# Rows of layer 3's heads through DRAM, and attention vectors of later layers made inside the first graph's layer 0

## The chip, the cores and the metric

The kernel runs on one core of a Trainium2 chip. The metric is device time in microseconds (us) of one execution, taken as the median of several. A core has engines that run side by side and each take their own instructions strictly in order: TensorE (PE, with PEld for the loading of its weights), VectorE (DVE), ScalarE (ACT), GpSimd (POOL) and SyncE (SP). They wait for each other by semaphores. In this kernel every DMA is issued from SP's queue.

## The reference, cut to what matters

16 graphs of 512 nodes and 256 features pass through four layers, each with a residual and a normalisation. Layers 0, 2 and 3 attend over the graph; layer 3 has four heads, an output head over their concatenation, and a small feed-forward part.

```python
def _gat_heads(x, adj, W, a):                       # layer 3: four heads, then one more
    Wh = jnp.einsum('bnf,hfo->bhno', x, W)
    f1 = jnp.einsum('bhno,ho->bhn', Wh, a[:, :O])
    f2 = jnp.einsum('bhno,ho->bhn', Wh, a[:, O:])
    e = f1[:, :, :, None] + f2[:, :, None, :]
    e = jnp.where(e > 0, e, LEAKY_ALPHA * e)
    e = jnp.where(adj[None, None] > 0, e, NEG_INF)
    attn = jax.nn.softmax(e, axis=-1)
    return jnp.einsum('bhnm,bhmo->bhno', attn, Wh)
...
x = _layernorm(x + _L0_gnn_ref(x, adj, ...), axis=-1)   # one head
x = _layernorm(x + _L1_gnn_ref(x, adj, ...), axis=-1)   # eight heads of scaled products
x = _layernorm(x + _L2_gnn_ref(x, adj, ...), axis=-1)   # one head
x = _layernorm(x + _L3_gnn_ref(x, adj, ...), axis=-1)   # four heads, output head, feed-forward
```

The two terms f1 and f2 of a node come out of the same product as Wh: the attention vectors are first multiplied into the weights (W times a), and the two columns that result stand behind the weights' own columns.

## The kernel before, in words

Work on a graph is cut into a front half ("f": layers 0, 1, 2) and a back half ("b": layer 3). While the front of graph t+1 runs, the back of graph t runs beside it; the last stages of the back from the index `CUT` on (before: the second feed-forward product and the normalisations) are left for the next round as the "end" ("e"). So there are 17 rounds that do work: the first has only a front, fifteen have both halves, the last has only a back, and a bare end follows. In each round every engine goes through a list written out by hand in `TURNS`: "2f 1b" means two steps of the front, then one of the back. A step that waits holds everything behind it on its engine. PSUM is three rings of banks: "s" (four banks) and "f" (two) for the front, "b" (two) for the back; PE may fill a bank only when its last content has been drained.

One head h of layer 3 goes like this (names are stages; the numbers behind them in the text are the head, "wh0" is stage wh of head 0):

- wh: PE makes Wh and its two terms, a bank for each of four tiles of nodes (L416); ACT and DVE copy them by turns to `whb` (L621, L803).
- fbc: f2 must lie as a row over all 128 partitions. PE turns each tile's column of `whb`, broadcast to 128 columns, into a bank (four transposes, L353); ACT reads the bank and makes leaky(f1 + f2) with the node's f1 as bias (`leaky`, L646, four tiles), DVE adds the mask and takes the maximum (L814).
- exp on ACT with row sums (L654); DVE takes the sums' reciprocals into `RZb` (L843); ptrans: PE turns the probabilities (L353), ACT and DVE copy them to `ptb`.
- zbc: PE turns the columns of reciprocal sums into a row in a bank (four transposes), ACT copies it to `rzbb` (L621).
- attn: PE makes the output, nodes along the free dimension, in two banks (L462); DVE multiplies with `rzbb` into `pre` (L892), then ELU. wh of head h+2 follows.

At the start SP issues all loads in one go (L294 to L307). PE waits until nine of them have landed, the four transposed weights among them (`s_early`, L328), makes all attention vectors of layers 0, 2 and 3 (L338 to L347), and waits for ACT's four copies of them into the weights (L350, L612 to L616) before its first round. DVE waits for them too (L799).

Of the kernel before, what the change touches and what calls it, by code (L numbers as in the profile page):

```python
# [60 lines left out]
CUT = STAGES["b"].index(("w2", 4))  # L61
# [8 lines left out]

def jobs_of(half, stage, h):
# [5 lines left out]
    if stage == "zbc":  # L77
        return [("zbc", h, 1)]
# [4 lines left out]
    banks = {"xpose": 2, "fbc": 1, "ptrans": T, "hattn": 1, "qk": 2 * K, "v": 2, "oproj": 2, "w1": 2, "w2": 2}  # L83
# [74 lines left out]
def graph_layers(nc, x, adj, w, out):  # L158
    ctx = ExitStack()
    with ctx:  # L160
# [36 lines left out]
        rzbb = sb("rzbb", [P, N])  # L197
# [14 lines left out]

        s_early = sem("first_weights_loaded")
        s_w = sem("weights_loaded")
# [6 lines left out]
        sloped = {"f": Count(sem("f_sloped"), 2 * (T - 1)), "b": Count(sem("b_sloped"), B_HEADS * (T - 1))}  # L221
# [7 lines left out]
        spread = Count(sem("spread"), K)  # L229
        ex_done = Count(sem("ex_done"), B_HEADS)  # L230
# [10 lines left out]
        def probs_at(half, h):  # L241

            return T * h if half == "b" else 0 if h == 0 else T + ROUNDS * HG

# [46 lines left out]
        def _(sp):  # L291
            zf = Z["f"][:, :, :, :].rearrange("p a t n -> p (a t n)")
            zb = Z["b"][:, :, :, :].rearrange("p a t n -> p (a t n)")
            sp.dma_start(x_in[:, :, :], x[0]).then_inc(x_loaded.sem, 16)  # L294
            sp.dma_start(zb[:, 0:T * N].bitcast(I32), adj).then_inc(s_adj, 16)
            loads = [(A0, "a0"), (A2, "a2"), (A3, "a3"), (A4, "a4"), (zf[:, 0:256], "w0t"), (zf[:, 256:768], "w2t"),
                     (zf[:, T * N:2 * T * N], "w3t"), (zb[:, T * N:2 * T * N], "w4t"),
                     (W0, "w0"), (BQK, "bqk"), (WQ, "wq"), (WK, "wk"), (WV, "wv"), (BV, "bv"), (WO, "wo"), (BO, "bo"),
                     (W2, "w2"), (W3, "w3"), (W4, "w4"), (FF1, "f1"), (B1, "b1"), (FF2, "f2"), (B2, "b2"),
                     (GAMMA, "gamma"), (BETA, "beta")]  # L300
            assert len(loads) == N_LOADS
            for dst, name in loads:
# [3 lines left out]
                early = name[0] == "a" or name.endswith("t") or name == "w0"  # L306
                sp.dma_start(dst, w[name]).then_inc(s_early if early else s_w, 16)  # L307

            def steps(half, b, stages):
                for stage, h in stages:  # L310
# [5 lines left out]
                    if (half, stage) == ("b", "store"):  # L316
                        sp.wait_ge(normed["b"].sem, normed["b"].at(b, 2 * T))
                        sp.dma_start(out[b], ob[:, :, :]).then_inc(stored.sem, 16)
                        yield

# [6 lines left out]
        def _(pe):  # L327
            pe.wait_ge(s_early, 16 * N_EARLY)  # L328
            pe.wait_ge(s_id, 3)
            zf = Z["f"][:, :, :, :].rearrange("p a t n -> p (a t n)")  # L330
            zb = Z["b"][:, :, :, :].rearrange("p a t n -> p (a t n)")
            w0t, w2t = zf[:, 0:256], zf[:, 256:768].rearrange("p (o f) -> p o f", o=K)
            w3t = zf[:, T * N:2 * T * N].rearrange("p (h o f) -> p h o f", h=H3, o=K)
            w4t = zb[:, T * N:2 * T * N].rearrange("p (o f) -> p o f", o=K)
            wa = rings["s"].bank[3]
            for k in range(K):
                fs = slice(k * P, (k + 1) * P)
                pe.matmul(wa[:, 2 * k:2 * k + 2], w0t[:, fs], A0[:, :], start=True, stop=True)  # L338
                for o in range(K):
                    pe.matmul(wa[:, 4 + 2 * k:6 + 2 * k], w2t[:, o, fs], A2[:, o, :], start=o == 0, stop=o == K - 1)  # L340
                for h in range(H3):
                    c = 8 + 8 * k + 2 * h
                    for o in range(K):
                        pe.matmul(wa[:, c:c + 2], w3t[:, h, o, fs], A3[:, o, h, :], start=o == 0, stop=o == K - 1)
            for k in range(H3 * K):
                for o in range(K):
                    last = pe.matmul(wa[:, 24 + 2 * k:26 + 2 * k], w4t[:, o, k * P:(k + 1) * P], A4[:, o, :],  # L347
                                     start=o == 0, stop=o == K - 1)
            last.then_inc(s_wa, 1)
# [46 lines left out]
            def wh(half, h, b):  # L396
# [4 lines left out]
                elif half == "f" or h == 0:  # L401
                    turned = ring(half, "xpose")
                    for k in range(K):
                        drained(turned, turned.at(b, "xpose", 2 if h == 9 else 0, k))
# [680 lines left out]
```

## Time and profile before

| | us |
|---|---|
| median of 3 executions | 2936.56 (2934.47 to 2939.07) |
| the profiled execution, its own time | 2933.98 |
| span in its trace | 2932.2 |
| PE busy | 2656.8 (91%) |
| DVE busy | 1749.5 (60%) |
| ACT busy | 1547.9 (53%) |
| POOL busy | 246.2 (8%) |

The page's chain that ended last lies 75% on PE, 15% on DVE, 6% on ACT. PE's matmuls are pipelined, so a busy time overlaps with the next instruction's start; what an instruction costs PE's queue is better read as the distance between two starts in the timeline. The DMA engines are used in the first 27 us and hardly after.

### The profile page before, as it was taken

What the parts mean: (1) busy time and instruction counts of PE and PEld (TensorE: products, weight loads), DVE (VectorE), ACT (ScalarE), POOL (GpSimd) and SP (SyncE); (2) the same over time, 40 slices, a digit from 0 to 9 for tenths busy, and PEclk for the clock granted to TensorE, in tenths of its full rate; (3) what the DMA queues carried; (4) which work ended last, traced back from release to release, by engine and by line L of the source; (5) the groups of instructions that cost most, each with busy time, mean ns of one, the idle gap of its engine ahead of it and who ended that gap; (6) DMA issues with size and microseconds to landing.
All of it is one profiled execution on the core that took longest, in us unless ns stands there. A gap on an engine that the chain in (4) does not pass through costs nothing.

```text
span 2932.2 us, 38124 instructions
## 1 busy us (share of the span) xinstructions
PE 2656.8 (91%) x13708; PEld 1843.1 (63%) x13708; DVE 1749.5 (60%) x4465; ACT 1547.9 (53%) x3493; POOL 246.2 (8%) x183
## 2 busy tenths in 40 slices
PE   6779899898989989899998989989898998989886
PEld 5455766666576666666666575766657666666644
DVE  1546665756756566665656666575675656667542
ACT  1447374554736546483654737455473654648341
POOL 0010100101010010101101010010101001010000
PEclk8889999999999999999999999999999999999997
DMA  3000000000000000000000000000000000000000
GB/s 127 1 8 1 8 8 1 15 1 15 1 1 15 1 15 1 15 1 1 15 1 15 1 8 8 1 15 1 15 1 1 15 1 15 1 8 1 1 8 7
DMA packets 10583, 27.49 MB, mean 9 GB/s; under 512 B 1696, under 2 KB 5024, under 8 KB 10016
## 3 DMA queue, kind: packets, MB, share of 16 engines
q1 hardware_dynamic: 10400, 25.05, 2.4%
q8 instruction: 114, 1.87, 0.3%
q14 instruction: 69, 0.57, 0.1%
HBM read 16.66 MB, written 8.39 MB: 9 GB/s over the span
## 4 chain that ended last, share of the span: by engine, by line
PE 75%; DVE 15%; ACT 6%; issue 4%; DMA 0%; POOL 0%; SPq 0%; DVEq 0%; ACTq 0%; POOLq 0%
PE b_ring L462 14%; PE b_ring L416 12%; PE f_ring L353 9%; PE s_ring L451 7%; PE b_ring L353 6%; PE s_ring L478 4%; PE b_ring L451 4%; PE s_ring L505 4%; PE s_ring L545 4%; PE s_ring L556 4%; PE s_ring L416 3%; DVE Zf L831 3%; PE b_ring L556 2%; PE b_ring L529 2%; ACT Zb L646 1%
## 5 line engine op out<-in xcount | busy, mean ns | idle before, releaser
L462 PE MATMUL b_ring<-ptb,whb 128*128 128x512 f32 x1024 | 464.1, 596 | 6.0 <-DVE ptb L803 6.0
L353 PE MATMUL f_ring<-ident,Zf 128*128 128x128 f32 x2560 | 395.5, 291 | 78.3 <-ACT Zf L654 60.4
L353 PEld LDWEIGHTS f_ring<-ident,Zf 128*128 128x128 f32 x2560 | 310.6, 148 | 225.6 <-issue 96.1
L663 ACT ACTIVATE Zf<-Zf,GQ 128x512 f32<-128x512 f32 x512 | 368.3, 721 | 42.8 <-DVE GQ L831 42.1
L831 DVE CUSTOM_DVE_ANT_0 Zf<-s_ring,mask 128x512 f32<-128x512 f32 x512 | 338.9, 682 | 75.5 <-PE s_ring L478 75.5
L621 ACT ACTIVATE whb<-b_ring 128x258 f32<-128x258 f32 x160 | 61.4, 384 | 517.3 <-PE b_ring L416 517.3
L462 PEld LDWEIGHTS b_ring<-ptb,whb 128*128 128x128 f32 x1024 | 184.8, 190 | 208.6 <-issue 206.3
L416 PE MATMUL b_ring<-W,xtb 128*128 128x258 f32 x1024 | 271.2, 396 | 34.9 <-DVE whb L803 10.7
L803 DVE COPY ptf<-f_ring 128x512 f32<-128x512 f32 x288 | 198.6, 690 | 143.7 <-PE f_ring L353 139.8
L621 ACT ACTIVATE ptf<-f_ring 128x512 f32<-128x512 f32 x352 | 204.8, 591 | 108.1 <-PE f_ring L353 107.4
L416 PEld LDWEIGHTS b_ring<-W,xtb 128*128 128x128 f32 x1024 | 183.4, 193 | 117.6 <-issue 49.4
L814 DVE CUSTOM_DVE_ANT_0 Zb<-Zb,mask 128x512 f32<-128x512 f32 x320 | 215.9, 709 | 38.1 <-ACT Zb L646 37.3
L416 PE MATMUL b_ring<-W,ht 128*128 128x258 f32 x1024 | 232.7, 385 | 3.9 <-DVE ht L865 3.9
L654 ACT ACTIVATE Zb<-Zb,Gb 128x512 f32<-128x512 f32 x320 | 230.0, 730 | 8.3 <-DVE Gb L814 8.3
L451 PE MATMUL s_ring<-whf,ptf 128*128 128x256 f32 (+1 forms) x1024 | 207.4, 369 | 26.6 <-issue 13.3
L416 PEld LDWEIGHTS b_ring<-W,ht 128*128 128x128 f32 x1024 | 194.5, 191 | 46.5 <-DVE ht L865 17.3
L646 ACT ACTIVATE Zb<-b_ring,whb 128x512 f32<-128x512 f32 x320 | 199.1, 691 | 38.6 <-PE b_ring L353 38.6
L451 PEld LDWEIGHTS s_ring<-whf,ptf 128*128 128x128 f32 x1024 | 181.9, 229 | 48.4 <-issue 19.2
L803 DVE COPY whb<-b_ring 128x258 f32<-128x258 f32 x160 | 67.3, 421 | 217.0 <-PE b_ring L416 217.0
L353 PE MATMUL b_ring<-ident,Zb 128*128 128x128 f32 x1280 | 182.0, 277 | 10.9 <-ACT ptb L621 4.2
L353 PEld LDWEIGHTS b_ring<-ident,Zb 128*128 128x128 f32 x1280 | 146.3, 141 | 55.2 <-issue 38.2
L621 ACT ACTIVATE ptb<-b_ring 128x512 f32<-128x512 f32 x240 | 136.0, 596 | 37.6 <-PE b_ring L353 37.5
(110 smaller groups left out, 3705.6 us busy)
## 6 DMA issues: line engine op xcount, KB each, us to landing
x_in<-x_dram SPq DMA_DIRECT2D x16, 512.0 KB, 3.5
out_dram<-ob SPq DMA_DIRECT2D x16, 512.0 KB, 2.6
W<-w_dram SPq DMA_DIRECT2D x2, 1024.0 KB, 11.1
Zb<-adj_dram SPq DMA_DIRECT2D x1, 1024.0 KB, 5.7
Zf<-w3t_dram SPq DMA_DIRECT2D x1, 1024.0 KB, 6.9
Zb<-w4t_dram SPq DMA_DIRECT2D x1, 1024.0 KB, 8.6
FF<-f_dram SPq DMA_DIRECT2D x2, 256.0 KB, 8.0
Zf<-w2t_dram SPq DMA_DIRECT2D x1, 256.0 KB, 4.8
```

The costliest lines, as they stand in the source:

```text
L353: return pe.transpose(r.ps(job)[:, col:col + width], src, ident[:, :])
L416: last = pe.matmul(r.ps(job)[:, t % per * n:(t % per + 1) * n], src[:, k, t * P:(t + 1) * P], wt, start=k == 0, stop=k == tiles - 1)
L451: last = pe.matmul(r.ps(job)[:, t % per * n:(t % per + 1) * n], pt(half, h)[:, j, t * P:(t + 1) * P], whs[:, j, 0:n], start=j == 0, stop=j ...
L462: last = pe.matmul(r.ps(job)[:, :], whb[:, h % 2, j, k * P:(k + 1) * P], pt(half, h)[:, j, :], start=j == 0, stop=j == T - 1)
L556: last = pe.matmul(r.ps(job)[:, t % 2 * D:(t % 2 + 1) * D], src[:, k, t * P:(t + 1) * P], weights[:, k, :], start=k == 0, stop=k == K - 1)
L621: act.activation(dst, src, ACT.Copy).then_inc(r.drained(job), 1)
L646: act.activation(z[:, t, :], r.ps(job)[:, :], ACT.Prelu, bias=whs[:, t, n:n + 1], alpha=slope(half, h)).then_inc(done, 1)
L654: act.activation(z[:, t, :], z[:, t, :], ACT.Exp, bias=G[half][:, which(half, h), t:t + 1], scale=-1.0, accum_out=ZS[half][:, which(half, ...
L663: act.activation(z, z, ACT.Exp, bias=GQ[:, q % 2, g:g + 1], scale=-1.0, accum_out=zs1[:, t, HG * m + g:HG * m + g + 1]).then_inc(probs["f" ...
L803: dve.tensor_copy(dst, src).then_inc(r.drained(job), 1)
L814: dve.tensor_tensor_reduce(z[:, t, :], z[:, t, :], mask[:, t, :], -1.0, 3e38, ALU.add, ALU.min, G[half][:, which(half, h), t:t + 1]).then_ ...
L831: dve.tensor_tensor_reduce(zround(q)[:, g, :], r.ps(job)[:, :], mask[:, t, :], -SCALE, 3e38, ALU.add, ALU.min, GQ[:, q % 2, g:g + 1]).then ...
```

## The change

Four things. (1) For the four heads of layer 3, not for its output head, fbc and zbc leave PE: SP writes the column of terms (512 numbers of 4 bytes, four per partition) to DRAM, waits until it is there, and loads it back as one row broadcast to 128 partitions (`f2b`, two buffers; `rzbb` for the reciprocal sums). ACT's `leaky` reads `f2b` instead of a PSUM bank, DVE's multiplication reads `rzbb` as the load left it, and ACT's copy of it is gone. SP's list gets 16 more steps in each round. (2) At the start PE waits for three loads only (w0t, a0, w0), makes layer 0's attention vector, and begins; the vectors of layer 3 are made behind fbc of the first graph's layer 0, those of layer 2 and the output head behind its attn. The transposed weights lie in other buffers, and the loads are reordered. (3) `CUT` lies before the first feed-forward product. (4) `TURNS` is written anew for all engines.

```diff
-CUT = STAGES["b"].index(("w2", 4))
+CUT = STAGES["b"].index(("w1", 4))
+def by_tensor(half, h):
+    return half == "f" or h == H3
...
     "sp": "1e 7b 1f 9b",
     "pe": "2e 2f 1e 3f 1e 1b 2f 1b 3f 5b 2f 1b 5f 1b 1f 2b 1f 2b 1f 1b 4f 2b 1f 1b 3f ..."
...
+        f2b, rzbb = sb("f2b", [P, 2, N]), sb("rzbb", [P, N])
+        f2_rows = nc.dram_tensor("f2_rows", (B, H3, T, P), F32, kind="Internal").ap()
+        rz_rows = nc.dram_tensor("rz_rows", (B, H3, T, P), F32, kind="Internal").ap()
...
+            loads = [(pre[:, 0:256], "w0t"), (A0, "a0"), (W0, "w0"), (zb[:, 0:T * N].bitcast(I32), "adj"),
+                     (A2, "a2"), (A3, "a3"), (A4, "a4"), (hts[:, 0:T * N], "w3t"), (pre[:, 256:768], "w2t"),
+                     (hts[:, T * N:2 * T * N], "w4t"),
...
+            def term_row(h, b):
+                nodes = rings["b"]
+                for t in range(T - nodes.size, T):
+                    job = nodes.at(b, "wh", h, t)
+                    sp.wait_ge(nodes.drained(job), nodes.count(job))
+                sp.dma_start(f2_rows[b, h].rearrange("t p -> p t"), whb[:, h % 2, :, D + 1],
+                             allow_slow_non_contiguous=True).then_inc(f2_out.sem, 16)
+                yield
+                sp.wait_ge(f2_out.sem, f2_out.at(b, 16 * (h + 1)))
...
+                sp.dma_start(f2b[:, h % 2, :], f2_rows[b, h:h + 1].rearrange("h t p -> h (t p)")
+                             .broadcast_to([P, N])).then_inc(f2_row.sem, 16)
+                yield
...
+            def sums_row(h, b):
+                sp.wait_ge(recips["b"].sem, recips["b"].at(b, h + 1))
+                sp.dma_start(rz_rows[b, h].rearrange("t p -> p t"), RZ["b"][:, h % 2, :], ...)
+                yield
+                sp.wait_ge(rz_out.sem, rz_out.at(b, 16 * (h + 1)))
...
+                sp.dma_start(rzbb[:, :], rz_rows[b, h:h + 1].rearrange("h t p -> h (t p)")
+                             .broadcast_to([P, N])).then_inc(rz_row.sem, 16)
+                yield
...
                 last.then_inc(r.full(job), 1)                      # fbc on PE
+                if (half, h, b) == ("f", 0, 0):
+                    attention_weights_3()
...
                             last.then_inc(r.full(job), 1)          # attn on PE, layer 0
+                            if (half, h, b) == ("f", 0, 0) and t == T - 1:
+                                attention_weights_24()
...
+                    else:                                          # leaky on ACT, heads 0 to 3
+                        row, done = f2b[:, h % 2, :], sloped[half].sem
+                        if t == 0:
+                            act.wait_ge(f2_row.sem, f2_row.at(b, 16 * (h + 1)))
...
-                    spread = rings["b"].at(b, "zbc", h)
-                    dve.wait_ge(rings["b"].drained(spread), rings["b"].count(spread))
+                    dve.wait_ge(rz_row.sem, rz_row.at(b, 16 * (h + 1)))
```

With the steps' names put in, the new list has on SP, in one round: the store of the last graph; out and row of the terms of head 0, of head 1, of the sums of head 0; out of the terms of head 2; the load of the next x; row of the terms of head 2; sums 1; terms 3; sums 2; sums 3. On PE around head 0: attn of layer 0, wh0 (four), one of wh1, xpose1 (two), one of wh1, qk (four), half of v, one of wh1, half of v, the last of wh1, ptrans0. On ACT there: xpose1, a tile of leaky, a copy of qk, a tile, a copy of qk, two tiles, then the copies of wh1, then exp0. Behind wh2 on PE: turn, ptrans1, scores, turn, ptrans1, turn, ptrans1, turn, ptrans1, turn, scores, half of attn1, two turns; on ACT there: exp and copy of the fourth turn, the four tiles of leaky of head 2, one exp, and a copy.

## Rows read from the trace of the kernel before

**Rows 1.** Busy time by stretch: a steady graph, its eight rounds, the last graph.
```profile
core 0: us, PE busy (x) PEld busy (x) DVE busy (x) ACT busy (x) POOL busy (x), PEclk, DMA share, GB/s
531.20:705.20 174.00, 162.81 (x854) 113.09 (x853) 109.28 (x280) 96.45 (x218) 15.44 (x11) 0.97 0.02 7
...
385.80:459.90 74.10, 72.31 (x392) 43.26 (x393) 52.49 (x129) 58.25 (x137) 1.22 (x2) 1.00 0.00 1
...
2794.00:2932.20 138.20, 100.10 (x365) 64.38 (x363) 48.22 (x115) 47.18 (x96) 4.53 (x3) 0.87 0.01 4
```

**Rows 2.** Groups by line and shape, whole span: busy us, mean ns, idle before.
```profile
L353 PE MATMUL b_ring<-ident,whb 128*128 128x128 f32 x320 | 52.2, 278 | 3.6 <-DVE whb L803 3.3 <-DVE ptb L803 0.4
L353 PE MATMUL b_ring<-ident,RZb 128*128 128x128 f32 x256 | 41.1, 284 | 9.6 <-DVE RZb L843 9.5
L621 ACT ACTIVATE rzbb<-b_ring 128x512 f32<-128x512 f32 x64 | 37.9, 591 | 15.9 <-PE b_ring L353 15.9
```

**Rows 3.** Timeline of PE within a steady graph: start, us, instructions merged, [idle before].
```profile
409.41 0.60 PE L353 MATMUL f_ring<-ident,Zf 128*128 128x128 f32 x4
409.85 0.60 PE L353 MATMUL b_ring<-ident,whb 128*128 128x128 f32 x4
410.35 3.67 PE L462 MATMUL b_ring<-ptb,whb 128*128 128x512 f32 x8
413.86 1.04 PE L353 MATMUL f_ring<-ident,Zf 128*128 128x128 f32 x8
414.83 1.14 PE L478 MATMUL s_ring<-qkt 32*128 32x512 f32 x8
415.90 3.70 PE L462 MATMUL b_ring<-ptb,whb 128*128 128x512 f32 x8
```

**Rows 4.** Timeline at the start: loads, attention vectors, layer 0 of the first graph.
```profile
5.54 0.62 SPq L307 DMA_DIRECT2D W<-w_dram  x1
...
23.79 6.95 PEld L347 LDWEIGHTS s_ring<-A,Zb 128*128 128x128 f32 x32
...
31.31 1.97 PE L353 MATMUL f_ring<-ident,x_in 128*128 128x128 f32 x8 [0.48 <-ACT W L616]
...
42.31 1.97 PE L353 MATMUL f_ring<-ident,Zf 128*128 128x128 f32 x8 [3.28 <-ACT Zf L654]
...
59.64 1.97 PE L353 MATMUL f_ring<-ident,xf 128*128 128x128 f32 x8 [5.88 <-DVE xf L940]
```

**Rows 5.** DMA issues by line: KB each, us to landing (whole span).
```profile
x_in<-x_dram SPq DMA_DIRECT2D x16, 512.0 KB, 3.5
out_dram<-ob SPq DMA_DIRECT2D x16, 512.0 KB, 2.6
Zf<-w0t_dram SPq DMA_DIRECT2D x1, 128.0 KB, 4.5
```

**Rows 6.** DMA in the first 40 us: GB/s by slice; packets, MB, share of 16 engines.
```profile
GB/s 0 33 209 406 426 410 170 335 426 426 418 426 398 338 406 378 364 349 348 347 350 358 357 367 352 347 56 0 0 0 0 0 0 0 0 0 0 0 0 16
...
q1 hardware_dynamic: 5936, 8.80, 63.0%
```

**Rows 7.** Timeline of PE where layer 3 begins in a steady graph.
```profile
541.52 1.10 PE L353 MATMUL f_ring<-ident,xf 128*128 128x128 f32 x8 [0.15 <-DVE xf L940]
543.09 1.14 PE L416 MATMUL b_ring<-W,xtb 128*128 128x258 f32 x4 [0.47 <-ACT Zb L646]
544.07 1.88 PE L545 MATMUL s_ring<-xtf,WQ 128*128 128x512 f32 x4
545.78 1.88 PE L545 MATMUL s_ring<-xtf,WK 128*128 128x512 f32 x4
```

**Rows 8.** Timeline of DVE in the same place.
```profile
540.09 1.38 DVE L940 TENSOR_SCALAR xf<-yf,MVf,RSf 128x256 f32<-128x256 f32 x4
```

**Rows 9.** Timeline of DVE and ACT in the last graph, head 0 of layer 3.
```profile
2797.30 0.43 DVE L803 COPY whb<-b_ring 128x258 f32<-128x258 f32 x1 [2.56 <-PE b_ring L416]
...
2798.23 2.42 ACT L646 ACTIVATE Zb<-b_ring,whb 128x512 f32<-128x512 f32 x4 [1.80 <-PE b_ring L353]
```

More of the change, by code:

```diff
@@ L77, in jobs_of @@
     if stage == "zbc":
-        return [("zbc", h, 1)]
+        return [("zbc", h, 1)] if half == "f" else []
+    if stage == "fbc":
+        return [("fbc", h, 1)] if by_tensor(half, h) else []
     if stage == "wh":
@@ L319, in steps @@
                         yield
+                    if (half, stage) == ("b", "wh") and h < H3:
+                        yield from term_row(h, b)
+                    if (half, stage) == ("b", "zbc"):
+                        yield from sums_row(h, b)
             for t in range(-1, B + 1):
@@ L345, in _ @@
[L345 to L349, printed above, removed]
-            pe.wait_ge(s_wa, 5)
+            hts = ht[:, :, :].rearrange("p k n -> p (k n)")
+            w0t, w2t = pre[:, 0:256], pre[:, 256:768].rearrange("p (o f) -> p o f", o=K)
+            w3t = hts[:, 0:T * N].rearrange("p (h o f) -> p h o f", h=H3, o=K)
@@ new lines, in _, with attention_weights_3 @@
+            w4t = hts[:, T * N:2 * T * N].rearrange("p (o f) -> p o f", o=K)
+            wa, wa2 = rings["b"].bank[0], rings["b"].bank[1]
+            for k in range(K):
+                last = pe.matmul(wa[:, 2 * k:2 * k + 2], w0t[:, k * P:(k + 1) * P], A0[:, :], start=True, stop=True)
+            last.then_inc(s_wa, 1)
+            def attention_weights_3():
+                pe.wait_ge(s_turned, 16 * N_TURNED)
+                for k in range(K):
+                    for h in range(H3):
+                        c = 8 * k + 2 * h
+                        for o in range(K):
+                            last = pe.matmul(wa[:, c:c + 2], w3t[:, h, o, k * P:(k + 1) * P], A3[:, o, h, :],
+                                             start=o == 0, stop=o == K - 1)
+                last.then_inc(s_wa, 1)
@@ new lines, in attention_weights_24 @@
+            def attention_weights_24():
+                for k in range(K):
+                    for o in range(K):
+                        pe.matmul(wa2[:, 2 * k:2 * k + 2], w2t[:, o, k * P:(k + 1) * P], A2[:, o, :],
+                                  start=o == 0, stop=o == K - 1)
+                for k in range(H3 * K):
+                    for o in range(K):
+                        last = pe.matmul(wa2[:, 4 + 2 * k:6 + 2 * k], w4t[:, o, k * P:(k + 1) * P], A4[:, o, :],
+                                         start=o == 0, stop=o == K - 1)
+                last.then_inc(s_wa, 1)
@@ L371, in xpose @@
                     src = xf
+                    if not later(b):
+                        pe.wait_ge(s_wa, 7)
                     pe.wait_ge(normed["f"].sem, normed["f"].at(b, 3 * T))
@@ L404, in wh @@
                         drained(turned, turned.at(b, "xpose", 2 if h == 9 else 0, k))
+                if half == "f" and not later(b):
+                    pe.wait_ge(s_wa, 2 if h == 0 else 7)
                 n = projected(half, h)[1] + 2
@@ L565, in steps @@
                         yield from xpose(half, h, b)
-                    elif stage == "fbc":
+                    elif stage == "fbc" and by_tensor(half, h):
                         yield from fbc(half, h, b)
@@ L628, in leaky @@
                 banks = 2 if (half, h) == ("f", 0) else T
-                z, job = zbuf(half, h), r.at(b, "fbc", h)
+                z = zbuf(half, h)
                 if half == "b" and h >= 2:
@@ L642, in leaky @@
                     act.wait_ge(nodes.drained(node), nodes.count(node))
[L643 to L646 removed]
+                    if by_tensor(half, h):
+                        job = r.at(b, "fbc", h)
+                        row = r.ps(job)[:, :]
+                        done = r.drained(job) if t == T - 1 else sloped[half].sem
+                        if t == 0:
+                            act.wait_ge(r.full(job), r.count(job))
+                    else:
+                        row, done = f2b[:, h % 2, :], sloped[half].sem
+                        if t == 0:
+                            act.wait_ge(f2_row.sem, f2_row.at(b, 16 * (h + 1)))
+                    act.activation(z[:, t, :], row, ACT.Prelu, bias=whs[:, t, n:n + 1],
                                    alpha=slope(half, h)).then_inc(done, 1)
@@ L806, in maxima @@
             def maxima(half, h, b):
-                r, z, i = ring(half, "fbc"), zbuf(half, h), head_index(half, h)
+                r, z = ring(half, "fbc"), zbuf(half, h)
                 for t in range(T):
-                    if t == T - 1:
+                    if t == T - 1 and by_tensor(half, h):
                         job = r.at(b, "fbc", h)
```

103 lines of the change are left out of this document (51 added, 52 removed), and 21 rows, old and new, of the table TURNS.

## The prediction

> **What bounds the kernel now.** I read the table of busy times by stretch first. A steady graph takes 174.0 us and PE is busy in 162.8 of them; within the eight attention rounds of layer 1, where the heads of layer 3 run beside them, it is 72.3 of 74.1, ACT 58.3, DVE 52.5 [rows 1]. There the sum of PE's instructions is the time, and an instruction less on PE is time gained until ACT or DVE comes last. Only the last graph, a back half with nothing beside it, is bound by latency: PE is busy in 100 of 138 us [rows 1]. The first 31 us are loads and attention vectors [rows 4]. So I cost three stretches apart: start, fifteen steady graphs, last graph. The groups by line [rows 2] give the counts of what goes, and the timeline [rows 3] what one costs PE's queue; the busy sums of [rows 2] overlap with their neighbours and would say too much.
>
> **Start: a gain of 17.3 us.** Before, PE's first transpose of x comes at 31.31, behind nine loads and all vectors [rows 4]. After, three loads lead. w0 is issued fourth instead of eleventh; the eleventh went out at 5.54 [rows 4], so the fourth does at about 2.0. A load of 128 KB in the crowd took 4.5 [rows 5]: it lands at about 6.5. Layer 0's vector is two matmuls, four instructions, at 6.95/32 = 0.22 us each [rows 4]: x goes in at 7.4, 23.9 earlier. Bounds: 5.5, if w0 lands as fast as a lone store does (2.6 [rows 5]), and 9, if the crowd behind it slows it. But the other vectors come back inside layer 0: 32 instructions (7.0 us) behind fbc, where PE idles 3.28 us today, and 40 (8.7 us) behind attn, where it idles 5.88 [rows 4]. They overflow by 3.7 and 2.9. 23.9 - 6.6 = 17.3. Fbc ends 7.7 after the first transpose (42.31 - 3.28 - 31.31 [rows 4]), so at 15; the 4 MB issued up to then are through by 14 (the first fourteen slices of [rows 6] add up to 4.4 MB): no wait for them. DVE's and ACT's waits for all vectors move to later places and hold nothing. With the bounds of the landing and of the overflow (none, if normalisation is late): 15 to 23.
>
> **Steady graph: what PE loses.** Seven of the eight groups of four transposes matter. A group costs the queue 0.44 to 0.50 from start to start [rows 3]; I take 0.44. Zbc's wait for the reciprocals, 9.5 us over 16 graphs, is 0.6 a graph [rows 2]. 7 x 0.44 + 0.6 = 3.7. The eighth, fbc of head 0, brings nothing of itself: xpose1 behind it waits for DVE's normalisation (0.15 left today [rows 7]), so its 0.44 becomes idle time. But today's 0.47 wait of wh1 for the bank that leaky 0 reads goes [rows 7]. PE is the bound by 72.3 of 74.1, but ACT has only 16 us of slack there and the order is rigid; I count 0.8 of the 3.7, between half (every second gap is refilled by another wait) and all: 2.9 + 0.47 = 3.4 (bounds 2.3 to 4.2). ACT loses four copies of 0.59 [rows 2], which helps to keep it behind. `leaky` reads SBUF instead of PSUM; no row shows that form, and the exponential from SBUF and the leaky from PSUM take nearly the same, so I put it at nothing, within 0.05 either way for each of 16 a graph, on an engine with slack. Moving `CUT` changes no sum: PE's order of w1 after attn of layer 2 is the same.
>
> **Steady graph: what the DMAs cost.** A row needs two DMAs in sequence. Neither form is in the trace. Nearest rows: a 512-KB store lands in 2.6, a load in 3.5 [rows 5]. At the 426 GB/s reached in [rows 6] 512 KB take 1.2, so 1.4 and 2.3 are left as latency. The write has 512 pieces of 4 bytes, 32 on each of 16 engines. The 5936 packets of the start took 63% of 16 x 40 us [rows 6], 0.068 us each, at 1.5 KB each: 32 of them 2.2. So 1.4 (free) to 3.6; I take 3.0, nearer to the row that counts packets. The load, 256 KB, is 2.3 + 0.6 = 2.9, from 2.3 to 4.4 (128 reads of the same 2 KB are shown nowhere). With SP's wake-ups L = 5.9 us from column to row, bounds 3.7 to 8.2.
>
> A page of the Trainium skill speaks against this write: "DMA: Bandwidth & Descriptors", "Rules for kernel authors", says that a strided last dimension lowers to one descriptor per element and should be rearranged; its load side has contiguous runs. By that rule the write would cost what the packets do, 3.6, L would be 6.5, and the gain of a steady graph 0.6 us smaller, the time 2890; no row here has such a write.
>
> How much of L is hidden I read from PE's new order. *Head 0.* The terms are out of PSUM when DVE has ended norm and the last copy: 540.09 + 1.38 [rows 8] + 0.43 [rows 9] = 541.9 on the trace's clock. ACT waits for the row, and behind it stand two copies of qk and then the first copy of wh1, six pieces of about 0.6 (four take 2.42 [rows 9]) and 0.4: 4.0. PE needs that copy's bank at the third of wh1: xpose1 from 541.5, 0.87 + 0.98, four of qk at 1.71 [rows 7], and half of v, as many columns as one of qk, so at about 551.9. L may be 551.9 - 0.2 - 4.0 - 541.9 = 5.8 before PE stops; beyond that it loses one for one. *Heads 2 and 3.* Behind wh2 PE has seven groups of 0.44 and one of scores, 1.07 [rows 3], so with a copy of 0.6 it is 4.7 us until ACT stands at leaky. What ACT then holds back (its four tiles and an exponential, 3.1) PE wants after scores, half of attn1 (3.5 [rows 3]) and three groups, 5.9 less a copy and wake-ups: some 2 us to spare, and about 6.5 of L are covered. Heads 1 and 3 are like it. *Sums.* They are wanted by DVE when attn's first bank is full, after ptrans, turns and 3.5 of attn itself, 8 us and more; but SP takes them in order behind the row of the next terms, which costs up to 3 us of it; DVE may wait some tenths, and turns behind it a little. SP's old steps, store and x load, have nothing waiting for them at once; the x load may slow the row of head 2 by a us. I put down 0.1 for head 0 and 0.5 for the rest. Net 3.4 - 0.6 = 2.8 a graph, 42 us over 15.
>
> **Last graph: a loss of 4.** Nothing covers L. Today leaky of head 0 starts 0.5 after the copy (2797.73 to 2798.23 [rows 9]); then 5.9 after: +5.4. Seven groups of 0.44 go, -3.1; the rows of heads 2 and 3 and the last sums cost perhaps 1.7. Bounds 1 to 8.
>
> **Sum.** -17.3 - 42 + 4 = -55 against the profiled execution's own 2933.98: 2879. The median of the runs shown stands 2.6 above that: 2881.
>
> **Rivals.**
> (a) *All of PE's saving arrives, and the start is short:* L under 5.8, 4.2 a graph, start 21: -21 - 63 + 2 = -82, 2855. For it: PE at 98% in the rounds. Against: ACT's 58 of 74, and head 0's terms.
> (b) *The rounds are held by the chain scores, maximum, exponential, turn instead:* half the saving, half of 3.7 plus 0.47 less 0.6 = 1.7 a graph: -17.3 - 25 + 4 = -38, 2898. For it: ACT holds front and back pieces in one rigid order. Against: PE's idle time there is 1.8 us in all [rows 1].
> (c) *The round trip is the new bound, slower than before:* at L = 8.2 head 0 loses 2.4 and heads 2 and 3 1.7 each, 5.8 in all against 3.4 gained; 15 x 2.4 = +36, last graph +6, start -17: +25, 2962. It is slower from L of about 7.7 on. For it: ACT is in order and holds copies of qk behind the row; the small write is unmeasured. Against: that L is the upper end of both DMAs at once.
> (d) *L of about 7.5, gain at the start eaten by the graphs:* within 0.2%, 2935.
>
> **Chances.** Forecast 0.44, (a) 0.20, (b) 0.18, (d) 0.06, (c) 0.12. A measurement of this kernel tells about 0.2% from no change. Faster 0.82, same 0.06, slower 0.12. The range goes from (a)'s better side, 2846, to 2931, between (b) and (d), which leaves (c), (d) and a little of (a) out.
>
> **What would show it.** No transposes of `RZb`, and 64 instead of 320 of `whb` columns; first transpose of x at 7 to 8 us, xpose1 of the first graph near 42; 171 us a steady graph; landing of the two new DMAs 3.0 and 2.9; PE's wait for ACT at the third of wh1 near zero; head 0 of the last graph 5 us later behind its copy. Wrong it would be if L is over 7, if ACT's wait for `f2b` shows up before qk's copies, or if PE's idle time grows by what its busy time loses.

## The result, and the profile after

The changed kernel takes 3788.25 us (3775.41 to 3798.97 in 4 runs) beside 2936.07 (2934.47 to 2939.07) before: 1.290 times as long, with a 95% interval of 1.286 to 1.294. The forecast was 2881. The profiled execution took 3791.3, its span is 3789.1, 857 more than before.

The page of the changed kernel begins with the busy times by engine; further down stand the shares of the chain that ended last, by engine and then by line.

```profile
PE 2755.3 (73%) x13196; PEld 1867.9 (49%) x13196; DVE 1726.6 (46%) x4465; ACT 1534.0 (40%) x3429; POOL 240.3 (6%) x183
...
DMA 42%; PE 36%; DVE 13%; ACT 4%; issue 3%; POOL 1%; SPq 0%; DVEq 0%; ACTq 0%; POOLq 0%
DMA rz_rows<-RZb 16%; DMA f_rows<-whb 16%; PE b_ring L495 11%; DMA rzbb<-rz_rows 7%; PE f_ring L426 4%; PE s_ring L633 4%; DMA f2b<-f_rows 3%; PE b_ring L530 3%; PE s_ring L530 3%; PE s_ring L495 3%; PE s_ring L559 2%; PE b_ring L426 2%; PE s_ring L586 2%; DVE Zf L920 2%; DVE ht L954 1%
```

The chain lay three quarters on PE before; now 42% of it are transfers. PE's instructions went as the change says: no transposes of `RZb` are left, and 64 of `whb` where [rows 2] had 320. The four transfers of a head, the load of x and the store, from the list of DMA issues (KB each, median us from issue to landing; [rows 5] is the view of before):

```profile
f2b<-f_rows SPq DMA_DIRECT2D x64, 256.0 KB, 4.9
rzbb<-rz_rows SPq DMA_DIRECT2D x64, 256.0 KB, 4.8
x_in<-x_dram SPq DMA_DIRECT2D x16, 512.0 KB, 13.0
out_dram<-ob SPq DMA_DIRECT2D x16, 512.0 KB, 2.6
...
f_rows<-whb SPq DMA_DIRECT2D x64, 2.0 KB, 8.9
rz_rows<-RZb SPq DMA_DIRECT2D x64, 2.0 KB, 10.7
```

A write of 2 KB takes 8.9 or 10.7 us and the load behind it 4.9 or 4.8, so a row takes 13.8 and 15.5. The store of 512 KB still lands in 2.6: what is slow is not the path to DRAM but this kind of write. The load of x, issued right behind the third write of terms, now takes 13.0 instead of 3.5.

A stretch of about one steady graph (its stores went out at 624.34 and 852.32), in the same columns as [rows 1], and the waits (us in all, times, longest):

```profile
624.30:853.00 228.70, 170.19 (x827) 116.28 (x826) 108.34 (x281) 95.73 (x214) 15.56 (x12) 0.87 0.11 14
```

```profile
ACT Zb L736 <- DMA f2b<-f_rows: 645.3, 64, 16.5
DVE pre L980 <- DMA rzbb<-rz_rows: 352.4, 61, 12.3
```

From store to store the thirteen graphs behind the first store took 228.2 us each in the mean, instead of 174.0. ACT waits for all 64 rows of terms, 10 us each, DVE for 61 of 64 rows of sums. PE has less to do and is busy for longer, 170.2 instead of 162.8: the granted clock of this stretch is 0.87 of 2.4 GHz where it was 0.97. From 671.50 to 684.00 it was 0.50, the lower of its two levels (1.2 GHz); PE had been idle for 3.50 us before that, and for 8.05 us within it (the timeline below). From 688.00 on, with PE at work again, it was 1.00.

The chain of one steady graph shows how the transfers lie (start, us, what):

```profile
631.97 8.41 DMA f_rows<-whb
640.39 5.12 DMA f2b<-f_rows
645.62 0.72 ACT Zb L736
646.34 0.58 ACT qkt L795
646.96 3.64 PE s_ring L633 x8
...
654.61 8.69 DMA f_rows<-whb
663.31 0.32 SPq L349
663.68 11.28 DMA rz_rows<-RZb
674.98 5.03 DMA rzbb<-rz_rows
680.03 0.70 DVE pre L980
680.78 2.09 PE b_ring L495 x4
...
690.32 9.72 DMA f_rows<-whb
700.06 0.32 SPq L349
700.43 10.41 DMA rz_rows<-RZb
710.86 4.75 DMA rzbb<-rz_rows
```

It is a loop that turns once a head. The write of the next head's terms (654.61) must land before SP can issue the row (L349) and, behind it in its list, the sums' write (663.68). When that and its row have landed, DVE can empty attn's bank (680.03), PE can make the next wh (680.78), and the next terms go out (690.32). Three landings in series, 25 of the loop's 35.7 us. The same idle time as PE sees it, in the timeline of the same stretch ([rows 7] is the place in the kernel before):

```profile
646.96 3.64 PE L633 MATMUL s_ring<-WV,xtf 128*128 128x256 f32 x8 [6.33 <-ACT qkt L795]
...
671.61 1.11 PE L426 MATMUL f_ring<-ident,Zf 128*128 128x128 f32 x4 [3.50 <-ACT Zf L755]
680.78 2.09 PE L495 MATMUL b_ring<-W,xtb 128*128 128x258 f32 x4 [8.05 <-DVE pre L980]
```

The start, in contrast, came out better than forecast ([rows 4] has the lines of before):

```profile
6.83 1.95 PE L426 MATMUL f_ring<-ident,x_in 128*128 128x128 f32 x8
...
16.42 4.59 PE L410 MATMUL b_ring<-A,ht 128*128 128x2 f32 x32
...
30.87 0.95 PE L417 MATMUL b_ring<-A,pre 128*128 128x2 f32 x8
31.68 3.71 PE L421 MATMUL b_ring<-A,ht 128*128 128x2 f32 x32
36.92 1.97 PE L426 MATMUL f_ring<-ident,xf 128*128 128x128 f32 x8 [1.52 <-DVE xf L1028]
```

Xpose1 of the first graph stands at 36.92 instead of 59.64: 22.7 gained. So the 857 us are: first store 38.4 later (395.8 against 357.4, start included), fourteen graphs at +54.1 (758), last graph about +61.

### The profile page after: what moved, and what is told of

It reads as the page before. It is cut to its first block, busy times and chain, and to the rows that moved or that the text cites. A ratio compares the mean times of both kernels' runs of the same rounds, so it can differ in the third digit from the quotient of the medians.

```text
span 3789.1 us, 37355 instructions
## 1 busy us (share of the span) xinstructions
PE 2755.3 (73%) x13196; PEld 1867.9 (49%) x13196; DVE 1726.6 (46%) x4465; ACT 1534.0 (40%) x3429; POOL 240.3 (6%) x183
## 2 busy tenths in 40 slices
DMA packets 96597, 61.26 MB, mean 16 GB/s; under 512 B 71328, under 2 KB 74656, under 8 KB 96032
## 4 chain that ended last, share of the span: by engine, by line
DMA 42%; PE 36%; DVE 13%; ACT 4%; issue 3%; POOL 1%; SPq 0%; DVEq 0%; ACTq 0%; POOLq 0%
DMA rz_rows<-RZb 16%; DMA f_rows<-whb 16%; PE b_ring L495 11%; DMA rzbb<-rz_rows 7%; PE f_ring L426 4%; PE s_ring L633 4%; DMA f2b<-f_rows 3%; PE b_ring L530 3%; PE s_ring L530 3%; PE s_ring L495 3%; PE s_ring L559 2%; PE b_ring L426 2%; PE s_ring L586 2%; DVE Zf L920 2%; DVE ht L954 1%
## 5 line engine op out<-in xcount | busy, mean ns | idle before, releaser
L426 PE MATMUL f_ring<-ident,Zf 128*128 128x128 f32 x2560 | 413.8, 295 | 295.4 <-ACT Zf L755 238.1
L543 PE MATMUL b_ring<-ptb,whb 128*128 128x512 f32 x1024 | 482.2, 618 | 3.3 <-DVE ptb L892 3.3
L495 PE MATMUL b_ring<-W,xtb 128*128 128x258 f32 x1024 | 287.5, 416 | 193.6 <-DVE pre L980 148.3
L736 ACT ACTIVATE Zb<-f2b,whb 128x512 f32<-128x512 f32 x256 | 166.7, 711 | 645.3 <-DMA f2b<-f_rows 645.3
L426 PE MATMUL b_ring<-ident,Zb 128*128 128x128 f32 x1280 | 205.7, 295 | 220.7 <-DVE pre L980 198.1
L495 PE MATMUL b_ring<-W,ht 128*128 128x258 f32 x1024 | 264.6, 422 | 80.8 <-DVE ht L954 80.8
L495 PEld LDWEIGHTS b_ring<-W,xtb 128*128 128x128 f32 x1024 | 198.6, 208 | 247.0 <-DVE pre L980 158.3
L495 PEld LDWEIGHTS b_ring<-W,ht 128*128 128x128 f32 x1024 | 216.0, 214 | 135.0 <-DVE ht L954 95.3
L980 DVE TENSOR_TENSOR pre<-b_ring,rzbb 128x512 f32<-128x512 f32 x128 | 84.3, 687 | 359.4 <-DMA rzbb<-rz_rows 352.4
L744 ACT ACTIVATE Zb<-Zb,Gb 128x512 f32<-128x512 f32 x320 | 226.5, 714 | 11.3 <-DVE Gb L903 11.3
L812 ACT ACTIVATE ex<-pre 128x1024 f32<-128x1024 f32 x80 | 84.1, 1051 | 270.6 <-DVE pre L980 237.5
```

The costliest lines, as they stand in the source:

```text
L426: return pe.transpose(r.ps(job)[:, col:col + width], src, ident[:, :])
L495: last = pe.matmul(r.ps(job)[:, t % per * n:(t % per + 1) * n], src[:, k, t * P:(t + 1) * P], wt, start=k == 0, stop=k == tiles - 1)
L543: last = pe.matmul(r.ps(job)[:, :], whb[:, h % 2, j, k * P:(k + 1) * P], pt(half, h)[:, j, :], start=j == 0, stop=j == T - 1)
L736: act.activation(z[:, t, :], row, ACT.Prelu, bias=whs[:, t, n:n + 1], alpha=slope(half, h)).then_inc(done, 1)
L744: act.activation(z[:, t, :], z[:, t, :], ACT.Exp, bias=G[half][:, which(half, h), t:t + 1], scale=-1.0, accum_out=ZS[half][:, which(half, ...
```

## The experiments

They ask three things in turn: which part loses, what makes the writes slow, and whether the loss can be had back. "Kernel before" always means runs beside it on the same chip, 2933.8 to 2936.2. A time without an interval is that of one execution.

**Only the start.** The kernel before with part (2) of the change alone: loads reordered, vectors within layer 0; turns and `CUT` of before.

```diff
+            loads = [(pre[:, 0:256], "w0t"), (A0, "a0"), (W0, "w0"), (zb[:, 0:T * N].bitcast(I32), "adj"),
...
+                if (half, h, b) == ("f", 0, 0):
+                    attention_weights_3()
 def by_tensor(half, h):
-    return half == "f" or h == H3
+    return True
```

> Only the start of the change: loads reordered, PE begins after three of them, later layers' attention vectors inside the first graph's layer 0; fbc and zbc of the heads stay on PE, CUT and the turns are those of before. Theory (the start's gain stands by itself): in the changed kernel the second transpose stage of the first graph came at 36.9 us instead of 59.6, so 2936 - 22.7 = 2913 us (2908 to 2920). Rival (the gain is lost later in the first front round, which has waits of its own): 2930 or more.

Measured: 2913.63 us, 0.9916 of before (0.9899 to 0.9932). Its steady graph is 174.1 as before, xpose1 of the first graph stands at 37.44. The start is worth the 22 us that the trace of the changed kernel shows, and nothing of the loss is there. In the profiled execution, the slowest of the four at 2918.02, 16.6 of it were left at the first store. No kernel that computes everything was clearly faster.

**Without the small writes.** The changed kernel, but the rows come from x.

```diff
-                sp.dma_start(f2_rows[b, h].rearrange("t p -> p t"), whb[:, h % 2, :, D + 1],
...
-                sp.wait_ge(f2_out.sem, f2_out.at(b, 16 * (h + 1)))
-                sp.dma_start(f2b[:, h % 2, :], f2_rows[b, h:h + 1].rearrange("h t p -> h (t p)")
+                sp.dma_start(f2b[:, h % 2, :], x[b, 0:1, 0:2, :].rearrange("h t p -> h (t p)")
```

> The changed kernel without the two small writes to DRAM of each head: both rows are loaded from the input x instead, the terms' row as one row broadcast to 128 partitions, the sums' row as 128 different rows of the same size (so terms and sums are wrong numbers; the waits for what made them stay). Theory (the writes and what stands behind them on SP are the whole loss; a row that takes 5 us is covered by PE's order): about 2936 - 23 - 15 x 2.9 = 2870 us (2850 to 2895), PE busy in over 90%. Rival (the new order, or the load alone, costs too): over 2913. On the load: if 4.9 us come from 128 reads of the same 2 KB, the sums' row lands in about 3.0 and the terms' row in 4.9; if not, both in 4.9.

Measured: 2855.62, a steady graph 170.4. The rows land in 3.4 (one row for all partitions) and 2.7 (128 different rows), faster than either of the two cases that were expected; ACT waits for them 44 us in all instead of 645, the chain has 0% on transfers and 73% on PE. So the new order is sound, PE's saving is real, and the writes, with what they do to the loads behind them, are the whole loss of 3788.25 - 2855.62 = 932.6 us.

**Rows in node order.** The rows stand in DRAM node by node, the four tiles side by side, so that the sums' write has 128 pieces of 16 bytes; those of terms stay 512 of 4, since `whb`'s column is strided. ACT and DVE read the row with a step of 16 bytes.

```diff
-        rz_rows = nc.dram_tensor("rz_rows", (B, H3, T, P), F32, kind="Internal").ap()
+        rz_rows = nc.dram_tensor("rz_rows", (B, H3, P, T), F32, kind="Internal").ap()
-                        row, done = f2b[:, h % 2, :], sloped[half].sem
+                        row, done = f2b[:, h % 2, :].rearrange("q (p t) -> q t p", t=T), sloped[half].sem
```

> The changed kernel with the rows kept in DRAM in the order node within tile first, tile second, so that a partition's four numbers lie together there; ACT and DVE read the loaded row with a stride. The sums' write is then 128 pieces of 16 bytes on both sides, the terms' write still has 512 pieces of 4 bytes on its SBUF side. Theory (time goes by the number of pieces, 0.23 us for each of an engine's 32): sums' write lands in 3 to 5 us instead of 10.7, terms' write stays at 8.9; 22 us less a graph, about 3460 us. Rival (scattered addresses in DRAM are what is slow): both land in 3 to 5, about 3110 us. Rival (a small write to DRAM takes 9 us anyway): both as before, about 3790.

Measured: 3391.22. The sums' write lands in 1.4 where it goes alone (4.3 in the median, most being issued right behind a row's load); the terms' write is still 7.3. About as expected: pieces of 16 bytes cure a write.

**Sums ahead of terms on SP.** SP issues the sums' write (the first `next(sums)`) before it waits for the next terms' write and loads their row (`next(terms)`).

```diff
-                        yield from sums_row(h, b)
+                        sums = sums_row(h, b)
+                        next(sums)
+                        yield
+                        if h + 1 < H3:
+                            next(terms)
+                            yield
+                        next(sums)
+                        yield
```

> The changed kernel with SP's steps in another order: the sums' write of head h is issued before SP waits for the terms' write of head h+1, so the two writes are in flight together. Theory (SP's single queue puts the two writes of neighbouring heads one behind the other in the chain that sets the time): about 9 us less for three heads of a graph, 15 x 27 = 400 less, about 3380 us (3300 to 3500). Rival (the latency of one row alone, not the order on SP, sets the time): over 3700.

Measured: 3686.68, a miss: 102 better where 408 were expected. DVE's wait for sums falls from 352 to 134 us, ACT's for terms rises from 645 to 737, and the chain by line now runs over the terms' transfers:

```profile
DMA f_rows<-whb 18%; PE b_ring L509 11%; DMA f2b<-f_rows 10%; PE f_ring L440 5%; DMA rz_rows<-RZb 4%; PE s_ring L647 4%; PE s_ring L544 3%; PE b_ring L544 3%; PE s_ring L509 3%; DVE Zf L934 2%; PE s_ring L573 2%; ACT Zb L750 2%; PE b_ring L
```

The two transfers of terms have 28% of the span, where in the changed kernel the two writes had 32%. So two loops of nearly equal length seem to have run side by side, and taking SP's order out of one shows the other; this is read from the chain and was not tested by itself. The order on SP alone is worth 102 us; the rest stays as long as the transfers do.

**Both writes in pieces of 16 bytes.** Node order, and DVE gathers the terms' column first.

```diff
+        fcol = sb("fcol", [P, 2, T])
+                                dve.tensor_copy(fcol[:, h % 2, :], whs[:, :, n + 1]).then_inc(gathered.sem, 1)
-                sp.dma_start(f2_rows[b, h].rearrange("t p -> p t"), whb[:, h % 2, :, D + 1],
...
+                sp.dma_start(f2_rows[b, h], fcol[:, h % 2, :]).then_inc(f2_out.sem, 16)
```

> As the kernel with the rows in node order, and DVE first gathers a head's column of terms into a tile of four numbers per partition (one copy of about 0.2 us), so that the terms' write too is 128 pieces of 16 bytes. Both consumers still read the row with a stride (leaky 1.20 us instead of 0.71, the multiplication 1.07 instead of 0.69, as measured before). Theory (time goes by pieces, and the new order covers about 5.8 us): terms' write lands in about 1.5 us, row in 4.5, so L = 6.2; with ACT's four strided pieces 2.0 us longer PE stops some 2.4 at head 0 and 1 to 2 at the other heads: about 6 us a graph more than without writes, 2940 us (2880 to 2990). Rival (SP's order, or any round trip behind the same queue, costs by itself): over 3200.

Measured: 3030.99, between theory and rival, and outside the theory's range. The terms' write is 1.4 now. Three groups by line show a price on the other side (busy us, mean ns, idle before):

```profile
L735 ACT ACTIVATE Zb<-f2b,whb 128x512 f32<-128x512 f32 x256 | 294.8, 1214 | 133.2 <-DMA f2b<-f_rows 133.2
L979 DVE TENSOR_TENSOR pre<-b_ring,rzbb 128x512 f32<-128x512 f32 x128 | 137.3, 1085 | 44.5 <-PE b_ring L541 39.3 <-DMA rzbb<-rz_rows 4.9
L1056 DVE COPY fcol<-whb 128x4 f32<-128x4 f32 x64 | 38.4, 601 | 6.1 <-issue 0.4
```

In the changed kernel `leaky` takes 711 ns and the multiplication 687. 16 x 0.50 on ACT, 8 x 0.40 and 4 x 0.60 on DVE are 13.6 us more work a graph; its steady graph is 181.7, 11.3 longer than without writes. How the 11.3 split was not measured.

The 601 ns of the gather are a mean of two kinds: 170 ns in the median, 2.03 us at head 0 (start, us; head 0 and head 2 of one graph):

```profile
721.05 2.35 POOL L853 TENSOR_TENSOR yf<-xf,BO 128x1024 f32<-128x1024 f32 x1 [1.50 <-DVE xf L1029]
721.39 2.03 DVE L1056 COPY fcol<-whb 128x4 f32<-128x4 f32 x1
...
762.77 0.17 DVE L1056 COPY fcol<-whb 128x4 f32<-128x4 f32 x1
```

The long one begins while an addition of GpSimd runs and ends with it (723.42 and 723.40), in this graph as in six others. It holds head 0's terms back by 1.9 us, SP issuing their write at 723.45, and PE then idles 2.11 us for a bank of wh1 (735.06), to which the longer `leaky` adds. Why DVE ends with GpSimd was not tried.

**The start, and the sums alone by DMA.** The kernel of "Only the start" with zbc off PE too, its row in the 16-byte form.

```diff
-        return [("zbc", h, 1)]
+        return [("zbc", h, 1)] if half == "f" else []
```

> The start of the change, and of the rows only the reciprocal sums, with 16-byte pieces in node order; terms stay on PE as before, so SP's queue holds nothing else; the turns are those of before without zbc. Theory: in the order of before the row is wanted 8 to 12 us after the reciprocals, the round trip is 1.4 + 4.5, so all of it is covered; PE loses four groups of 0.44 and 0.6 of waits a graph, of which 0.8 count: 2913.6 - 15 x 1.9 = 2885 us (2870 to 2900). Rival (DVE's strided multiplication, 0.38 us longer eight times a graph, or the row's landing take it back): 2908 or more.

Measured: 2914.84, 0.9931 of before (0.9914 to 0.9947): nothing gained or lost against the start alone. DVE waits 4.8 us in all for the rows, so the round trip is hidden, and the multiplication takes 1090 ns. The rival's time was right; that the longer multiplication takes the gain back is its reading, and was not tested by itself.

**Fewer pieces.** Rows from x again; the waits stay, for shorter writes: 128 pieces of 4 bytes for terms, 256 for sums, at the same places in DRAM.

```diff
-                sp.dma_start(f2_rows[b, h].rearrange("t p -> p t"), whb[:, h % 2, :, D + 1],
+                sp.dma_start(f2_rows[b, h, 0:1].rearrange("t p -> p t"), whb[:, h % 2, 0:1, D + 1],
```

> As the kernel whose rows come from the input x, but the small writes are issued and waited for again, shorter: the terms' write with one tile's column only (128 pieces of 4 bytes), the sums' write with two tiles (256 pieces of 4 bytes scattered in DRAM). The rest of the terms and sums is not written. Theory (a base of 1.4 us and 0.23 us for each piece of an engine): terms' write 3.2 us, sums' write 5.0 alone, up to 2 more behind a row's load; total about 2900 us (2870 to 2990). Rival (4 bytes at scattered addresses cost a fixed 7 to 9 us, whatever their number): both over 7, total over 3400.

Measured: 3429.05, the rival's side. Landings of the two writes, terms and then sums:

```profile
DMA to landing us min/median/max: 6.4/7.2/10.2
...
DMA to landing us min/median/max: 6.7/7.9/10.1
```

128 pieces take 6.4 at the least, 256 take 6.7, 512 in the changed kernel 8.2. So the number of pieces is not it, and a theory "fixed price of writes of 4 bytes" was left, against one that I had not thought of: that neighbours hold each other up.

**The same pieces, apart from each other.** As the last, but terms 512 bytes apart in DRAM, and sums as 128 pieces of 8 bytes, 16 bytes apart.

```diff
-                sp.dma_start(f2_rows[b, h, 0:1].rearrange("t p -> p t"), whb[:, h % 2, 0:1, D + 1],
+                sp.dma_start(f2_rows[b, h, :, 0:1], whb[:, h % 2, 0:1, D + 1],
```

> As in the kernel with fewer pieces, the rows are loaded from x (so the terms and sums that layer 3 uses are wrong numbers: the round trip's content is left out), and the waits for two short writes stay. Terms: 128 pieces of 4 bytes, as there, but each 512 bytes from the next in DRAM. Sums: 128 pieces of 8 bytes, 16 bytes apart. Theory 'size': a piece of 4 bytes is slow wherever it goes: terms land in 6.4 at the least and 7.2 in the median as before; pieces of 8 bytes stand between (1.4 to 6.7). Rival 'neighbours': what is slow is that many pieces fall into one stretch of 512 bytes of DRAM, so that each waits for the one before: terms land in about 1.4 to 2.0; the sums, 16 bytes apart with 128 pieces in 2 KB, stay at 6 or more. Time: by the rival, with terms at 2 and sums at 7, about 3050 (between 2856 without writes and 3429 with both, the terms' chain being the longer one); by the size theory with sums at 1.4 to 2, about 3100 to 3200, with sums at 7 about 3430.

Measured: 2858.68. The transfers, by line:

```profile
f_rows<-whb SPq DMA_DIRECT2D x64, 0.5 KB, 1.4
rz_rows<-RZb SPq DMA_DIRECT2D x64, 1.0 KB, 2.8
```

128 pieces of 4 bytes in 1.4 us where the same pieces side by side took 7.2. Between these two writes of terms only the places in DRAM differ: it is the neighbours. The rival's guess that 16 bytes are still too near was wrong (the sums' write is 1.4 at the least too, more only behind a load), and with it its time of 3050.

**All pieces, apart.** Both writes whole, 512 pieces of 4 bytes; terms 512 bytes apart, sums 16 bytes apart; rows from x.

```diff
-        rz_rows = nc.dram_tensor("rz_rows", (B, H3, T, P), F32, kind="Internal").ap()
+        rz_rows = nc.dram_tensor("rz_rows", (B, H3, T, P, 4), F32, kind="Internal").ap()
+                sp.dma_start(rz_rows[b, h, :, :, 0].rearrange("t p -> p t"), RZ["b"][:, h % 2, :],
```

> Rows loaded from x (the terms and sums that layer 3 uses are wrong numbers, the round trip's content is left out), and both short writes whole again, 512 pieces of 4 bytes each, as in the changed kernel; but no two neighbours: the terms' pieces lie 512 bytes apart in DRAM, those of the sums 16 bytes apart. Theory 'neighbours': 128 pieces of 4 bytes in lines of their own landed in 1.4; with 32 instead of 8 on each of 16 engines at 0.068 each the terms land in 3.0, which is the prediction's term; the sums in 3.0 too where they go out alone, up to 5 behind the load of a row. With loads of 3.3 and 3.0 the time is then the prediction's sum, 2860 to 2890 (e9 with 128 pieces had 2859). Rival 'number of pieces': 512 pieces take over 6 us wherever they lie; then the round trip is over 10 us again and the time over 3200. If sums land much later than terms, 16 bytes apart is still too near.

Measured: 2864.25, within the theory's 2860 to 2890. Terms, then sums, and the steady graph:

```profile
DMA to landing us min/median/max: 1.8/1.9/3.1
...
DMA to landing us min/median/max: 2.2/3.3/4.3
```

```profile
676.76:847.58 170.82, 157.94 (x823) 108.68 (x822) 107.47 (x280) 95.13 (x214) 15.02 (x11) 0.98 0.07 19
```

The bytes, the pieces and their number are those of the changed kernel, the waits too; only the places differ, and what the rows are loaded from, and 8.9 becomes 1.9. PE's instructions are the same too, and are busy for 157.9 us at a granted clock of 0.98, for 170.2 at 0.87 in the changed kernel: of the 57.9 us between the two stretches 12.3 are PE's longer busy time, at the lower clock, and 45.6 idle time.

**Four writes instead of one.** The changed kernel whole, each write as four, of every fourth partition, so that within one DMA no piece has a neighbour.

```diff
+                for j in range(4):
+                    sp.dma_start(f2_rows[b, h].rearrange("t (q j) -> j q t", j=4)[j], whb[j::4, h % 2, :, D + 1],
```

> The changed kernel whole, nothing left out, with one thing other: each short write goes as four DMAs, one behind the other on SP (0.37 apart), of every fourth partition: the pieces of one DMA lie 16 bytes apart in DRAM, and the four fill each other's gaps. Theory 'neighbours meet in flight': a piece is slow where its neighbour of the same DMA is on its way at the same time; four DMAs of 128 pieces (1.4 each, the start of the last 1.1 behind the first) land in about 2.5 to 3.0, the row loads as with undisturbed writes (3.3 to 3.8): 2870 to 2900, faster than any whole kernel so far (2913.6). Rival 'pieces of one place wait for each other whatever DMA brings them': four pieces still meet in each 16 bytes within 1.5 us, and the last lands as late as in the changed kernel or later (6.4 and more): 3400 or more. In between, if only those on one DMA engine meet: 4 to 5 us, 2950 to 3100.

Measured: 3562.00, 1.2125 of before (1.2101 to 1.2148): the rival. SP's queue shows it (start, us of issuing, count), and the chain in the same place:

```profile
604.63 2.53 SPq L341 DMA_DIRECT2D f_rows<-whb  x4
612.48 0.33 SPq L350 DMA_DIRECT2D f2b<-f_rows  x1
```

```profile
606.56 5.90 DMA f_rows<-whb
612.48 4.20 DMA f2b<-f_rows
```

Single ones of the four landed in 1.8 at the least over the whole run, here the last takes 5.9, and all together 7.8. Pieces hold each other up also where different DMAs bring them, when they are on their way together. The kernel is still 226 us faster than with one write.

The loss was not had back: of the kernels that compute everything, those with all rows through DRAM took 3031 and more, and the three kernels at 2855 to 2865 leave out what the rows hold.

## Why the prediction was wrong, step by step

**The write: the step that failed.** The prediction priced 512 pieces by the packets of the start, 1.4 to 3.6, and took 3.0. It measured 8.9 for terms and 10.7 for sums. Counting was right to ask for and turned out cheap: from 128 to 512 pieces in places of their own the write goes from 1.4 to 1.9, so 24 more per engine cost about 0.02 us each, less than the 0.068 taken. What no row priced is where the pieces land: four of 4 bytes in each 16 bytes of DRAM. The upper bound was taken from the packets of loads, 1.5 KB each and to places of their own ([rows 6]), as if it bounded every packet; it is no bound for packets of another size to shared places. The Trainium skill's rule that the prediction weighed ("DMA: Bandwidth & Descriptors", "Rules for kernel authors": one descriptor per element for a strided last dimension) agrees with the count: 71328 packets under 512 bytes in the changed kernel, 1696 before, and 128 writes of 512 pieces are 65536. The price of 3.6 that the prediction put on them, and with it the 2890, was far short.

**The load.** Forecast 2.9, bounds 2.3 to 4.4; measured 4.9 and 4.8 in the changed kernel, 3.4 for one row to all partitions with no write beside it, 2.7 for different rows. The step's value was fair for a lone load. The further 1.5 came with the slow writes. Two runs bear on the reason: the same row from x, beside the shorter slow writes, took 3.8 (fewer pieces), and a row read back behind fast writes took 3.8 too (both writes in pieces of 16 bytes). Each adds 0.4; what makes up the rest stays open.

**L, and what hides it.** L was put at 5.9, its upper end at 8.2; it is 13.8 for terms and 15.5 for sums. With a write of 1.9 and a load of 3.3, L is 5.2 (684.38, the write's issue, to 686.29 and on, in the kernel with all pieces apart), and there the mean of thirteen graphs gains 174.0 - 170.5 = 3.5, where the prediction had 3.4 - 0.6 = 2.8. So the reading of PE's new order and the count of transposes held, and an L of 5.2 is covered: at head 0 the copy that PE needs for the third of wh1 ends at 693.80, and PE comes to it at 694.62. The cover there is 6.0 by this estimate (5.2 and the 0.8 to spare), beside the 5.8 of the prediction; where it ends at the other heads no run shows.

**Sums: mis-judged.** "8 us and more" of cover, and SP's list "up to 3 us of it". In the changed kernel SP's list costs the sums up to 9 (write of terms at 654.61, sums' write at 663.68). With the writes apart DVE waits 5.2 us for sums in the whole run, so the cover itself is there. The step named the right queue, but priced it with the same too short write; and it did not see that SP's list ties the two round trips of neighbouring heads into one loop.

**Start.** Forecast 17.3 (15 to 23), measured 22.7. x is turned at 6.83 (7.4), 24.5 earlier (23.9). The difference is the vectors, whose overflow was put at 6.6 and is 24.5 - 22.7 = 1.8: 72 instructions at 0.22 us by [rows 4] were 15.7 us; they took 9.25, 0.13 each. They read their weights from other buffers now and come at another time; why the same instructions take little more than half was not tried. It is not the clock: granted were 1.00 from 23.79 to 31.30 before and 1.00 from 31.68 to 35.40 after.

**Last graph.** Forecast +4, measured about +61. With the writes apart, the stretch from first to last store less fourteen steady graphs (of 170.5, and 174.0 before) is 134.4 us, beside 135.1 before: nothing is lost. The wait of head 0 is there as forecast (6.08 idle ahead of `leaky`), and the rest of the saving makes up for it.

**The rivals.** (c), the round trip as the new bound, was the right mechanism with the right place (PE held at qk's copies of head 0: 6.33 idle before v) and a chance of 0.12; its L of 8.2 was called "the upper end of both DMAs at once". By its own lines, 8.0 for head 0 and 7.3 each for two more, L of 13.8 gives a loss of 22.6 a graph. The kernel lost 57.9 against the same order with its writes apart; 12.3 of it are PE's longer busy time at the lower clock, which leaves 23 for what (c) left out. That the sums' two landings are most of it is read from the chain; the 23 is a difference, not a measurement. The signs named at the end were good ones: L over 7, ACT's wait for `f2b` ahead of qk's copies, and PE's idle time growing (from 11.2 to 58.5 in a stretch of one graph) all showed. Where L was about as short as the prediction had it, the time came near its sum: 2864.25 with L of about 5, beside the forecast 2881 and inside its range. The gain was larger there, 72 where 55 were forecast.

## What to carry to other kernels

Price a DMA that scatters small pieces by a measured write of the same piece size, with the pieces as far apart in DRAM, not by packets of another kind; where no row shows it, the range has no upper end yet, and one run of that write alone is worth more than any sum. When two round trips share one in-order queue, draw the loop that they make over neighbouring heads before calling either of them hidden. And split a change: its start part alone gives 2913.63, and all that came on top of it cost 875 us.

## What the runs showed of the hardware

Writes from SBUF to DRAM in pieces of 4 bytes, side by side, took 6.4 us at the least for 128 pieces and 8.2 for 512; the same pieces 512 bytes apart 1.4 and 1.8, 16 bytes apart 2.2 (512 pieces), and pieces of 16 bytes side by side 1.4 (128 pieces). Four tiles of one partition side by side, so that the neighbours come from one place in SBUF, are slow too (7.3 in the median). Splitting into four DMAs helps little (7.8 for all, beside 8.9). So pieces of 4 bytes wait for each other when they lie side by side, and little or not at all when they begin 16 bytes apart. Which stretch of DRAM they must share to wait was not measured: no distance between 4 and 16 bytes was run, and over any longer stretch the pieces side by side are also four times as many as those 16 bytes apart.

The Trainium skill ("DMA: Bandwidth & Descriptors", "Specifications") says that below 512 bytes the DMA engines read, change and write back. Writers of one place could then have to wait in turn, which fits the runs, but no trace here shows the reading back. Sharing 512 bytes alone did not make a write slow: pieces of 4 bytes 16 bytes apart share them with 31 others, and landed in 2.2 us at the least, beside 1.8 for pieces 512 bytes apart.

An operand in SBUF read with a step of 16 bytes cost ACT 1214 instead of 711 ns for 512 elements, and DVE 1085 instead of 687. A gather of four strided elements per partition took DVE 170 ns in the median, and 2.03 us where an addition of GpSimd ran beside it: it ended when that did.
